# A decoder layer on eight cores: group 0's attention probabilities kept in fp32, one fp32 matmul per head

## The chip, the cores and the metric

One Trainium2 chip (trn2), all 8 cores. Each core works on 4 of the 32 batch rows; nothing is exchanged between cores. The time of a run is the device time of the slowest core in microseconds (us), from one launch. The kernel was run three times. The profile is of core 0, the slowest in the profiled execution.

## What is computed

For a batch row x of 128 tokens and width 512 the reference does three steps, each added to x:

1. x + L0(layernorm(x)): a layer with in- and out-projections (512 to 1536, 512 to 512), keys and values rotated, and a sum over the tokens of their normalised product.
2. x + cross attention. Queries are the normed x, 32 heads of width 16; keys and values are both the context (128 tokens, width 128, 8 groups of 16). Four heads share one group of keys and values.
3. x + a mixture of low-rank experts around an FFN (512 to 2048 to 512, two experts of eight for each token).

The change is in step 2:

```python
scores = jnp.einsum('bkgsd,bktd->bkgst', qh, kh) * scale
attn = jax.nn.softmax(scores, axis=-1) / DROPOUT
out = jnp.einsum('bkgst,bktd->bkgsd', attn, vh)
```

## The kernel before

All sizes are in the program, and each engine has its own list of instructions, written out by hand: PE (matmuls), DVE, ACT, POOL and SP (which issues all DMAs). The engines meet through semaphores only. A core's 4 rows are two groups of GB = 2 rows, group 0 and group 1; group 0 goes ahead, and parts of group 1's first layer are woven between the steps of group 0's attention.

**Precision.** Matmuls are exact to nearly fp32 by splitting: an fp32 operand is a high half (its fp16 value) plus a low half (what is left, in fp16), and a product is three fp16 matmuls, high x high, high x low, low x high. A high half is a copy on ACT or DVE, a low half a subtraction on DVE or POOL.

**Values.** `vst` holds the context of two rows, 128 tokens by 128, in fp32. `high_values` (ACT, L732) writes their high halves to `vx` and `low_values` (DVE, L1010) the low ones; `vx` also has a column of constants, so that the matmul gives the sum of the probabilities as its 17th column. Group 1's context is loaded into `vst` by SP (L486) once `low_values` of group 0 is through, and split again during the FFN of group 0.

**The softmax loop of a group.** It has 16 steps n = 0..15 (row b = n // 8, key group u = n % 8); one step is the four heads of a key group.
- `shifted_scores` (PE, L1549) is two matmuls of 256 columns (L1559) into one of two banks: the "pair" of the step. It waits for the exponentials of step n-2, which free the bank.
- `exps` (ACT, L753) takes the exponential of the bank, 128 x 512, into `ex[n % 4]` in fp32 (L760), a ring of RING = 4 buffers. It waits for the low half of step n-4.
- The high half `exh` is made by `high_exp` on ACT (L768) for even n, issued after the exponential of the next odd step, and by `split_exp` on DVE (L1049) for odd n. The low half `exl` is made by `low_exp` on POOL (L592) for even n and by `split_exp` on DVE (L1051) for odd n.
- `weigh_values` (PE, L1563) is issued LAG = 4 steps later. For each of the four heads it has three fp16 matmuls (L1582 to L1584), with the 128 x 128 probabilities as the loaded weights and 17, 16 and 17 columns of values streamed. So it is twelve weight loads and twelve matmuls.
- `divide_values` and `add_attention` (DVE, together `end_row`, L1191) follow each half row.

Beside the loop of group 0, at fixed steps, stand on PE `sum_tokens(1,1)` at n = 3 (L1478), the four chunks of `project_y(1,0)` at n = 12 to 15 (L1496, three matmuls of 512 columns each), `turn_h3(0,0)` at n = 17 (L1410, fp32 transposes), and behind it `project_y(1,1)` whole, then `adapter_and_router(0,0)`, `turn_h3(0,1)`. On ACT: `high_product(1,1)` at n = 0, `scale_q(1,0)` at n = 1, `high_weights` (L683, a piece of 128 x 2048) at n = 5, `scale_q(1,1)` at n = 7. On DVE: `low_product(1,1)` (L980) at n = 1, `low_weights` (L925) at n = 2 and 10, `split_qa`, `make_a`, the norm of row 0 (`stats_x2`, `make_h3`), and at the end `low_h3(0,1)` and `make_x1(1,1)` (L1000). The W2 loads on SP (L435 to L442) wait for `make_x1(1,1)`, as they go to memory that group 1's first layer uses until then; the first FFN steps of group 0 need ACT, which splits a W2 piece (L865) in front of them.

**Keys.** The keys are split once, stored to HBM in fp16 and spread from there by `spread_keys` (SP, L444): six DMAs for each group, issued after the store has landed; the constant rows (L478) go before them. The first scores for the maximum (`scores_for_max`, L1545) need them. `split_max` (L1039, L1040) ends each row of these.

**Other fp32 matmuls.** The kernel has two per group, `ones` x `drho` in `turn_routing` (L1607), 128 columns each.

Of the kernel before, what the change touches and what calls it, by code (L numbers as in the profile page):

```python
# [25 lines left out]
P = 128  # L26
# [72 lines left out]
def build(nc, x_d, keys_d, ctx_d, kconst_d, w_in_d, cols_d, b_kv_d, w_out_d, b_out_d,  # L99
          a1r_d, b_r_d, w1t_d, w2t_d, b2_d, b1t_d, a2t_d, b2t_d, rope_d, kd_d, out_d):  # L100
    ctx = ExitStack()
    with ctx:
        def sb(name, shape, dt=F32):
            return ctx.enter_context(nc.sbuf_tensor(name, shape, dt))
# [100 lines left out]
        kx = sb("kx", [P, GB, KVH, 2, P], F16)  # L205
        vst = sb("vst", [P, GB, P])
        vx = sb("vx", [P, GB, KVH, 2 * DH + 1], F16)
        Qx0 = sb("Qx0", [P, NH, SLOT], F16)
# [71 lines left out]
        kx_in = sig("keys_spread", 6, 16)  # L280
        v_in = sig("v_loaded", 1, 16)
        stats1 = sig("stats1_ready", GB)
        norm1 = sig("norm1_ready", 1)
# [149 lines left out]
        def _(sp):  # L433
# [38 lines left out]
            sp.dma_start(kd_d.rearrange("a b n t -> n a b t"), khl[:, :, :, :]).then_inc(s_kd, 16)  # L472
            sp.dma_start(vst[:, :, :], ctx_d[0:GB].rearrange("b t n -> t b n")).then_inc(v_in.sem, 16)

# [7 lines left out]
            for i in range(W_OUT + 6, BEFORE_W2):  # L482
                load_piece(i)

            sp.wait_ge(v_lo.sem, v_lo.count(0))
            sp.dma_start(vst[:, :, :], ctx_d[GB:2 * GB].rearrange("b t n -> t b n")).then_inc(v_in.sem, 16)  # L486

# [13 lines left out]
        def _(pool):  # L501
# [83 lines left out]
            def low_exp(g, b, u):  # L585
                n = KVH * b + u
                pool.wait_ge(ex_hi_a.sem, ex_hi_a.count(g, n // 2 + 1))
                if n >= RING:

                    pool.wait_ge(pv_done.sem, pv_done.count(g, n - RING + 1))  # L590
                i = n % RING
                pool.tensor_tensor(exl[i], ex[i], exh[i], ALU.subtract).then_inc(ex_lo_p.sem, 1)  # L592
# [50 lines left out]
            add_bout(1, 1)  # L643
            for n in range(0, GB * KVH, 2):
                low_exp(0, *divmod(n, KVH))
                if n == KVH + 4:
                    ffn_norm(0, 0)
            ffn_norm(0, 1)
            xc.end()
# [18 lines left out]
        def _(act):  # L668
# [63 lines left out]
            def high_values(g, b):  # L732
                act.wait_ge(v_in.sem, v_in.count(g))
                if g:

                    act.wait_ge(pv_done.sem, pv_done.count(g - 1, KVH * (b + 1)))
                act.activation(vx[:, b, :, 0:DH], vst[:, b, :].rearrange("p (g e) -> p g e", g=KVH), ACT.Copy, scale=SQ).then_inc(v_hi.sem, 1)
# [15 lines left out]
            def exps(g, b, u):  # L753
                n = KVH * b + u
                act.wait_ge(st_ps.sem, st_ps.count(g, n + 1))
                if n >= RING:

                    low = ex_lo_v if n % 2 else ex_lo_p
                    act.wait_ge(low.sem, low.count(g, (n - RING) // 2 + 1))
                act.activation(ex[n % RING], AB[1 + u % 2][:, :], ACT.Exp, scale=SCORE_SCALE / (SQ * SQ), bias=lnsa[:, :]).then_inc(ex_rdy.sem, 1)  # L760
# [80 lines left out]
            high_product(1, 0)  # L841
            high_values(0, 0)
            high_values(0, 1)
            second_queries(0, 0, 1)
# [5 lines left out]
            for n in range(GB * KVH):  # L850
                exps(0, *divmod(n, KVH))
                if n % 2:
                    high_exp(0, *divmod(n - 1, KVH))
                if n == 0:
                    high_product(1, 1)
                if n == 1:
                    scale_q(1, 0)
                if n == 5:
                    high_weights(W_OUT + 8)
                if n == 7:  # L860
                    scale_q(1, 1)
# [46 lines left out]
        def _(dve):  # L908
            dve.memset(ones[:, :], 1.0).then_inc(s_const, 1)
            dve.memset(vx[:, :, :, DH:DH + 1], SQ).then_inc(s_const, 1)  # L910
            dve.memset(lnsa[:, :], float(np.log(SA))).then_inc(s_const, 1)
            for e in range(NE):
# [97 lines left out]
            def low_values(g, b):  # L1010
                dve.wait_ge(v_hi.sem, v_hi.count(g, b + 1))
                dve.scalar_tensor_tensor(vx[:, b, :, DH + 1:], vst[:, b, :].rearrange("p (g e) -> p g e", g=KVH), SQ,
                                         vx[:, b, :, 0:DH], ALU.mult, ALU.subtract).then_inc(v_lo.sem, 1)
# [28 lines left out]
            def split_exp(g, b, u):  # L1042
                n = KVH * b + u
                dve.wait_ge(ex_rdy.sem, ex_rdy.count(g, n + 1))
                if n >= RING:

                    dve.wait_ge(pv_done.sem, pv_done.count(g, n - RING + 1))
                i = n % RING
                dve.tensor_copy(exh[i], ex[i]).then_inc(ex_hi_v.sem, 1)  # L1049
                dve.wait_ge(ex_hi_v.sem, ex_hi_v.count(g, n // 2 + 1))  # L1050
                dve.tensor_tensor(exl[i], ex[i], exh[i], ALU.subtract).then_inc(ex_lo_v.sem, 1)  # L1051
# [203 lines left out]
            for u in range(KVH):  # L1255
                take_max(0, 1, u)
                if u == 0:
                    first_queries(0, 0, 1)
                if u == 1:
                    low_product(1, 0)  # L1260
                if u in (2, 3):
                    low_values(0, u - 2)
                if u == 6:
                    make_a(1, 0)
# [4 lines left out]
            for n in range(GB * KVH):  # L1269
                if n % 2:  # L1270
                    split_exp(0, *divmod(n, KVH))
                if n == 1:
# [121 lines left out]
        def _(pe):  # L1394
# [168 lines left out]
            def weigh_values(g, b, u):  # L1563
                n = KVH * b + u
                if u == 0:
                    pe.wait_ge(v_lo.sem, v_lo.count(g, b + 1))

                    pe.wait_ge(max_done.sem, max_done.count(g))
                if u % 4 == 0 and b:

                    pe.wait_ge(on_rdy.sem, on_rdy.count(g, u // 4 + 1))
                low = ex_lo_v if n % 2 else ex_lo_p
                pe.wait_ge(low.sem, low.count(g, n // 2 + 1))
                high = ex_hi_v if n % 2 else ex_hi_a
                pe.wait_ge(high.sem, high.count(g, n // 2 + 1))
                for a in range(2):
                    for q in range(2):
                        at = (HPG * (u % 4) + 2 * q + a) * (DH + 1)
                        out = AB[3 + u // 4][:, at:at + DH + 1]
                        cs = slice((a * 2 + q) * P, (a * 2 + q + 1) * P)  # L1580
                        hi, lo = exh[n % RING][:, cs], exl[n % RING][:, cs]
                        mm(out, hi, vx[:, b, u, 0:DH + 1], start=True, stop=False, skip_group_check=True)  # L1582
                        mm(out[:, 0:DH], hi, vx[:, b, u, DH + 1:], start=False, stop=False, skip_group_check=True)
                        last = mm(out, lo, vx[:, b, u, 0:DH + 1], start=False, stop=True, skip_group_check=True)  # L1584
# [287 lines left out]
N_PCONST = 10  # L1872
N_CONST = 3 + NE
N_ROWS = 3
# [61 lines left out]
```

## Time and profile before

| | |
|---|---|
| median of 3 runs | 303.29 us (296.8, 303.29, 303.63) |
| span of the profiled execution, slowest core | 303.3 us (cores 292.2 to 303.3) |
| PE busy | 254.0 us (84%) |
| DVE busy | 213.6 us (70%) |
| ACT busy | 154.8 us (51%) |
| POOL busy | 108.0 us (36%) |
| chain that ended last, by engine | PE 49%, DVE 26%, issue 7%, POOL 7%, ACT 5%, DMA 4% |
| mean granted TensorE clock, core 0 | 0.834 |

The profile is one execution, recorded by the hardware profiler. Its own time is its span; it agrees with the median run. An engine's busy share is a mean over stages with different limits, so a change in one stage is read from the rows of that stage. PEld is TensorE's loading of weights, which runs beside its matmuls; a matmul's record begins when the engine takes it up and ends, by a model, when its last result is out, so consecutive ones overlap, and the distance of starts is what one costs. [...] `[x <-y]` at a row's end is idle time of the engine before it and what ended it.

### The profile page before, as it was taken

To read this page: it belongs to the slowest core of one execution; us is meant where nothing else is said; L and a number is where in the kernel's file an instruction comes from. 1 tells how busy PE (TensorE), PEld (TensorE's weight loads), DVE (VectorE), ACT (ScalarE), POOL (GpSimd) and SP (SyncE) were. 2 spreads that over 40 slices of the span, in tenths; PEclk is the share of its full clock that TensorE was granted. 3 is DMA by queue.
4 is the path that set the end of the run, shared out by engine and by line. 5 is a ranking of instruction groups with operands and counts; after the bars stand their busy time and mean duration, and the time that the engine had idled before them with its cause. 6 is when DMAs were issued, how large, how long until landed. Compare 5 with 4: busy or idle time off the path is not lost.

```text
span 303.3 us, 5677 instructions; the slowest of 8 cores (292.2 to 303.3 us)
## 1 busy us (share of the span) xinstructions
PE 254.0 (84%) x2130; PEld 161.3 (53%) x2130; DVE 213.6 (70%) x422; ACT 154.8 (51%) x298; POOL 108.0 (36%) x130
## 2 busy tenths in 40 slices
PE   7799778855455597779999999889799989999994
PEld 7645434444333343566777765455445655666651
DVE  2779968897859998786877688676944447433344
ACT  1688738662279740058685546656402354333340
POOL 1883962995706333200221113346500012111120
PEclk9999959995855566886888888888758999999998
DMA  6999495204022001195200000000000100000001
GB/s 170 291 267 247 93 277 137 88 0 138 2 73 82 0 20 36 32 257 175 95 0 2 0 3 0 0 2 3 2 35 0 37 1 2 0 0 2 0 3 69
DMA packets 15210, 20.05 MB, mean 66 GB/s; under 512 B 8272, under 2 KB 9296, under 8 KB 14544
## 3 DMA queue, kind: packets, MB, share of 16 engines
q1 hardware_dynamic: 15184, 19.70, 23.1%
q8 instruction: 17, 0.28, 0.4%
q14 instruction: 9, 0.07, 0.1%
HBM read 18.38 MB, written 1.31 MB: 65 GB/s over the span
## 4 chain that ended last, share of the span: by engine, by line
PE 49%; DVE 26%; issue 7%; POOL 7%; ACT 5%; DMA 4%; DVEq 0%; SPq 0%; POOLq 0%; ACTq 0%
PE bank L1626 13%; PE bank L1669 13%; PE bank L1632 4%; PE bank L1646 3%; PE bank L1521 3%; PE bank L1631 3%; DMA region_b<-in_w2t 3%; DVE w_in_and_w_out_then_w L925 2%; DVE negm L1032 2%; DVE w L925 2%; PE bank L1545 2%; PE bank L1496 2%; DVE ffn_scratch L1051 2%; DMA X<-in_x 2%; DVE Qx L1039 2%
## 5 line engine op out<-in xcount | busy, mean ns | idle before, releaser
L604 POOL TENSOR_TENSOR ffn_scratch<-ffn_scratch 128x256 f16<-128x256 f32 x32 | 23.3, 729 | 111.6 <-ACT ffn_scratch L792 111.6
L785 ACT ACTIVATE OUT<-bank,cols 128x256 f32<-128x256 f32 x64 | 29.9, 468 | 49.4 <-PE bank L1632 43.9
L1669 PE MATMUL bank<-w_in_and_w_out_then_w,hs 128*128 128x512 f16 x192 | 54.0, 420 | 0.4 <-issue 0.4
L1626 PE MATMUL bank<-xnT_then_h3T,w 128*128 128x256 f16 x384 | 52.6, 295 | 0.1
L1626 PEld LDWEIGHTS bank<-xnT_then_h3T,w 128*128 128x128 f16 x384 | 39.6, 105 | 9.9 <-issue 0.5
L1157 DVE TENSOR_TENSOR hs<-ffn_scratch,hs 128x256 f16<-128x256 f32 x32 | 19.8, 618 | 29.9 <-ACT hs L794 29.9
L1669 PEld LDWEIGHTS bank<-w_in_and_w_out_then_w,hs 128*128 128x128 f16 x192 | 17.6, 104 | 19.8 <-issue 10.3
L1032 DVE TENSOR_REDUCE negm<-bank 128x4 f32<-128x512 f32 x32 | 21.3, 684 | 7.7 <-PE bank L1545 7.6
L1631 PE MATMUL bank<-zT,lb1h 128*128 128x256 f16 x64 | 18.7, 293 | 2.4 <-ACT OUT L785 1.8
L1632 PE MATMUL bank<-zT,lb1l 64*128 64x256 f16 x64 | 18.7, 293 | 0.0
L592 POOL TENSOR_TENSOR qas<-EX,qas 128x512 f16<-128x512 f32 x8 | 11.0, 1377 | 20.3 <-ACT qas L768 20.3
L925 DVE SCALAR_TENSOR_TENSOR w_in_and_w_out_then_w<-region_b,w_in_and_w_out_then_w 128x1024 f16<-128x1024 f32 (+2 forms) x13 | 16.4, 1270 | 0.8 <-ACT w_in_and_w_out_then_w L683 0.8
L1147 DVE TENSOR_TENSOR ffn_scratch<-OUT,rhoB 128x256 f32<-128x256 f32 x32 | 13.3, 414 | 3.6 <-ACT OUT L785 3.6
L592 POOL TENSOR_TENSOR ffn_scratch<-QA,KV 128x512 f16<-128x512 f32 x8 | 12.4, 1553 | 9.1 <-ACT KV L768 9.1
L792 ACT ACTIVATE ffn_scratch<-ffn_scratch 128x256 f16<-128x256 f32 x32 | 13.0, 408 | 3.5 <-DVE ffn_scratch L1147 3.5
L683 ACT ACTIVATE w_in_and_w_out_then_w<-region_b 128x2048 f16<-128x2048 f32 (+2 forms) x9 | 12.9, 1430 | 3.6 <-DMA region_b<-in_w2t 3.0
L1404 PE MATMUL bank<-idb 128*128 128x128 f16 x166 | 13.0, 254 | 2.0 <-POOL idb L509 2.0
L1153 DVE SCALAR_TENSOR_TENSOR ffn_scratch<-OUT,ffn_scratch 128x256 f32<-128x256 f32 x32 | 13.6, 425 | 1.1
L760 ACT ACTIVATE EX<-bank,lnsa 128x512 f32<-128x512 f32 x16 | 10.8, 691 | 6.4 <-PE bank L1559 6.0
L760 ACT ACTIVATE QA<-bank,lnsa 128x512 f32<-128x512 f32 x16 | 10.7, 695 | 6.3 <-PE bank L1559 5.9
L1404 PEld LDWEIGHTS bank<-idb 128*128 128x128 f16 x166 | 12.5, 117 | 2.1 <-POOL idb L509 2.0
L772 ACT ACTIVATE xnT_then_h3T<-bank 128x512 f16<-128x512 f32 x4 | 2.4, 597 | 21.6 <-PE bank L1410 21.6
(232 smaller groups left out, 610.0 us busy)
## 6 DMA issues: line engine op xcount, KB each, us to landing
hs<-in_w1t SPq DMA_DIRECT2D x4, 1024.0 KB, 5.7
region_b<-in_w2t SPq DMA_DIRECT2D x4, 1024.0 KB, 9.3
X<-in_x SPq DMA_DIRECT2D x2, 512.0 KB, 6.8
hs<-in_w_in SPq DMA_DIRECT2D x2, 512.0 KB, 7.4
region_b<-in_w_in SPq DMA_DIRECT2D x2, 512.0 KB, 10.5
region_b<-in_w_out SPq DMA_DIRECT2D x1, 1024.0 KB, 18.7
region_b<-in_b1t SPq DMA_DIRECT2D x2, 512.0 KB, 5.7
out_x<-OUT SPq DMA_DIRECT2D x4, 256.0 KB, 2.1
```

The source lines that it names most:

```text
L592: pool.tensor_tensor(exl[i], ex[i], exh[i], ALU.subtract).then_inc(ex_lo_p.sem, 1)
L604: pool.tensor_tensor(t2s[:, s, 1, :], T2[:, s, :], t2s[:, s, 0, :], ALU.subtract).then_inc(t2_lo.sem, 1)
L760: act.activation(ex[n % RING], AB[1 + u % 2][:, :], ACT.Exp, scale=SCORE_SCALE / (SQ * SQ), bias=lnsa[:, :]).then_inc(ex_rdy.sem, 1)
L785: act.activation(out[:, c % 2, :], HB[g][c][:, 0:T], ACT.Gelu_apprx_tanh, bias=b1c[:, c:c + 1], scale=1.0 / (SX * SW)).then_inc(done.sem, 1)
L925: low = dve.scalar_tensor_tensor(lo[:, cs], staged(i, rows)[:, cs], scale, hi[0:rows, cs], ALU.mult, ALU.subtract)
L1032: dve.tensor_reduce(negm[:, b, HPG * u:HPG * (u + 1)], AB[3 + u % 2][:, :].rearrange("p (h t) -> p h t", h=HPG), AX.X, ALU.max, negate=Tru ...
L1157: dve.tensor_tensor(hs[:, 1, c, :], HS[:, c % 2, :], hs[:, 0, c, :], ALU.subtract).then_inc(hs_lo.sem, 1)
L1404: mm(bank[:, 0:P], idb[:, :], idb[:, :], start=True, stop=True)
L1626: mm(HB[g][c][:, 0:T], w1[:, wp, k, cs], h3T[:, xp, k, :], start=(k == 0 and (xp, wp) == PASSES[0]), stop=False, skip_group_check=True)
L1631: mm(HB[g][c][:, 0:T], lb1h[:, cs], zT[:, k, :], start=False, stop=False, skip_group_check=True)
L1632: return mm(HB[g][c][:, 0:T], lb1l[:, cs], zT[0:ER, k, :], start=False, stop=True, skip_group_check=True)
L1669: mm(bank[:, :], hs[:, xp, c, b * S:(b + 1) * S], w2[:, wp, c, :], start=(c == 0 and (xp, wp) == PASSES[0]), stop=False, skip_group_check= ...
```

## The change

Group 0 no longer splits its probabilities or its values. Its values are loaded by two DMAs (one a row) into a new fp32 buffer `vf`, as 8 groups of 17 numbers for each token, the 17th a constant 1 set by a memset; each piece of such a DMA is 64 bytes. `weigh_values` of group 0 has one fp32 matmul for each head, with the fp32 exponential `ex[n % 4]` as weights and 17 columns of `vf`. `exps` of group 0 waits for `weigh_values` of step n-4, which frees the ring's buffer. `vst` is loaded once, with group 1's context, early; `high_values` and `low_values` run for group 1 only. Group 1's loop is as before, with its semaphore counts taken from 0.

```diff
+        vf = sb("vf", [P, GB, KVH, DH + 1])
@@ SP
-            sp.dma_start(vst[:, :, :], ctx_d[0:GB].rearrange("b t n -> t b n")).then_inc(v_in.sem, 16)
+            for b in range(GB):
+                sp.dma_start(vf[:, b, :, 0:DH], ctx_d[b].rearrange("t (g e) -> t g e", g=KVH)).then_inc(vf_in, 16)
+            sp.dma_start(vst[:, :, :], ctx_d[GB:2 * GB].rearrange("b t n -> t b n")).then_inc(v_in.sem, 16)
...
-            sp.wait_ge(v_lo.sem, v_lo.count(0))
-            sp.dma_start(vst[:, :, :], ctx_d[GB:2 * GB].rearrange("b t n -> t b n")).then_inc(v_in.sem, 16)
@@ POOL
-            for n in range(0, GB * KVH, 2):
-                low_exp(0, *divmod(n, KVH))
-                if n == KVH + 4:
-                    ffn_norm(0, 0)
-            ffn_norm(0, 1)
+            for b in range(GB):
+                ffn_norm(0, b)
@@ ACT, exps
                 if n >= RING:
-                    low = ex_lo_v if n % 2 else ex_lo_p
-                    act.wait_ge(low.sem, low.count(g, (n - RING) // 2 + 1))
+                    if g:
+                        low = ex_lo_v if n % 2 else ex_lo_p
+                        act.wait_ge(low.sem, low.count(0, (n - RING) // 2 + 1))
+                    else:
+                        act.wait_ge(pv_done.sem, pv_done.count(0, n - RING + 1))
@@ ACT, lists
-            high_values(0, 0)
-            high_values(0, 1)
...
-                if n % 2:
-                    high_exp(0, *divmod(n - 1, KVH))
@@ DVE
+            dve.memset(vf[:, :, :, DH:DH + 1], 1.0).then_inc(s_const, 1)
...
-                if u in (2, 3):
-                    low_values(0, u - 2)
...
-                if n % 2:
-                    split_exp(0, *divmod(n, KVH))
@@ PE, weigh_values
+                    if g:
+                        pe.wait_ge(v_lo.sem, v_lo.count(0, b + 1))
+                    else:
+                        pe.wait_ge(vf_in, 16 * GB)
...
+                else:
+                    pe.wait_ge(ex_rdy.sem, ex_rdy.count(0, n + 1))
...
+                        if g == 0:
+                            last = mm(out, ex[n % RING][:, cs], vf[:, b, u, :], start=True, stop=True, skip_group_check=True)
+                            continue
```

## Rows read from the trace of the kernel before

**Rows 1.** Chain of work that ended last, end of group 0's softmax: start us, us, what
```profile
116.64 0.69 DVE ffn_scratch L1051
...
124.67 0.69 DVE X L1000
125.38 7.59 DMA region_b<-in_w2t
```

**Rows 2.** Windows: PE, PEld, DVE, ACT, POOL busy (count), granted clock, DMA share, GB/s
```profile
92.00:98.00 6.00, 3.34 (x56) 2.16 (x57) 5.97 (x5) 5.81 (x9) 3.81 (x3) 0.50 0.13 44
...
104.00:110.00 6.00, 5.62 (x61) 3.08 (x59) 5.93 (x6) 3.87 (x7) 2.91 (x3) 0.50 0.01 3
110.00:117.00 7.00, 4.03 (x62) 2.68 (x60) 6.34 (x12) 1.89 (x3) 3.25 (x4) 0.80 0.26 56
```

**Rows 3.** Windows of one line each: DVE L1049, DVE L1051, POOL L592, in this order
```profile
88.00:118.00 30.00, 4.30 (x8) 0.57 0.18 53
88.00:118.00 30.00, 8.05 (x8) 0.57 0.18 53
88.00:118.00 30.00, 11.78 (x8) 0.57 0.18 53
```

**Rows 4.** Timeline of PE in the loop: start us, us, line, operation, count, idle before
```profile
92.92 0.35 PE L1478 MATMUL bank<-ones,region_b 128*128 128x1 f16 x8 [2.23 <-DVE region_b L980]
93.13 0.59 PE L1559 MATMUL bank<-KV,kx 128*128 128x256 f16 x2
93.51 0.22 PE L1582 MATMUL bank<-vx,qas 128*128 128x17 f16 x1
...
93.88 0.59 PE L1559 MATMUL bank<-KV,kx 128*128 128x256 f16 x2
...
103.37 0.61 PE L1559 MATMUL bank<-ffn_scratch,kx 128*128 128x256 f16 x2 [2.87 <-ACT EX L760]
...
108.37 1.44 PE L1496 MATMUL bank<-w_in_and_w_out_then_w,region_b 128*128 128x512 f16 x3
...
111.75 0.95 PE L1496 MATMUL bank<-w_in_and_w_out_then_w,region_b 128*128 128x512 f16 x3
...
117.73 4.29 PE L1496 MATMUL bank<-w_in_and_w_out_then_w,region_b 128*128 128x512 f16 x12
```

**Rows 5.** Line L1607, the fp32 matmuls, core 0: duration ns min/median/max, first and last start
```profile
L1607 PEld LDWEIGHTS bank<-routing,ones x8: 192/204/224, 131.7 to 238.6; 128*128 128x128 f32 x8
L1607 PE MATMUL bank<-routing,ones x8: 275/308/422, 131.7 to 238.7; 128*128 128x128 f32 x8
```

**Rows 6.** Timeline, fp32 weight loads: L1607 on cores 0 and 6, L1410 on core 0
```profile
131.70 0.34 PEld L1607 LDWEIGHTS bank<-routing,ones 128*128 128x128 f32 x2
...
131.47 0.30 PEld L1607 LDWEIGHTS bank<-routing,ones 128*128 128x128 f32 x2 [0.17 <-DVE routing L1122]
...
122.57 0.21 PEld L1410 LDWEIGHTS bank<-idf,XN 128*128 128x128 f32 x2 [0.28 <-DVE XN L1072]
```

**Rows 7.** Timeline of ACT in the loop
```profile
95.61 1.90 ACT L683 ACTIVATE w<-hs 128x2048 f16<-128x2048 f32 x1
97.41 1.25 ACT L760 ACTIVATE QA<-bank,lnsa 128x512 f32<-128x512 f32 x2
```

**Rows 8.** Timeline of SP, PE, DVE and POOL around group 0's first scores
```profile
37.90 2.86 SPq L473 DMA_DIRECT2D vst<-in_ctx  x1
40.80 1.83 SPq L478 DMA_DIRECT2D kx<-in_kconst  x2
46.53 2.79 SPq L449 DMA_DIRECT2D kx<-keys_split  x6
...
54.85 0.60 PE L1545 MATMUL bank<-kx,KV 128*128 128x256 f16 x4
...
65.75 4.86 DVE L1039 TENSOR_SCALAR Qx<-negm 128x32 f16<-128x32 f32 x1
...
65.24 4.05 POOL L525 TENSOR_TENSOR w<-hs,w 128x2048 f16<-128x2048 f32 x1
```

More of the change, by code:

```diff
@@ L281, in build @@
         v_in = sig("v_loaded", 1, 16)
+        vf_in = sem("v_of_group0_loaded")
         stats1 = sig("stats1_ready", GB)
@@ L586, in low_exp @@
                 n = KVH * b + u
-                pool.wait_ge(ex_hi_a.sem, ex_hi_a.count(g, n // 2 + 1))
+                pool.wait_ge(ex_hi_a.sem, ex_hi_a.count(0, n // 2 + 1))
                 if n >= RING:
@@ L732, in high_values @@
             def high_values(g, b):
-                act.wait_ge(v_in.sem, v_in.count(g))
-                if g:
-                    act.wait_ge(pv_done.sem, pv_done.count(g - 1, KVH * (b + 1)))
+                act.wait_ge(v_in.sem, v_in.count(0))
                 act.activation(vx[:, b, :, 0:DH], vst[:, b, :].rearrange("p (g e) -> p g e", g=KVH), ACT.Copy, scale=SQ).then_inc(v_hi.sem, 1)
@@ L1010, in low_values @@
             def low_values(g, b):
-                dve.wait_ge(v_hi.sem, v_hi.count(g, b + 1))
+                dve.wait_ge(v_hi.sem, v_hi.count(0, b + 1))
                 dve.scalar_tensor_tensor(vx[:, b, :, DH + 1:], vst[:, b, :].rearrange("p (g e) -> p g e", g=KVH), SQ,
@@ L1049, in split_exp @@
                 dve.tensor_copy(exh[i], ex[i]).then_inc(ex_hi_v.sem, 1)
-                dve.wait_ge(ex_hi_v.sem, ex_hi_v.count(g, n // 2 + 1))
+                dve.wait_ge(ex_hi_v.sem, ex_hi_v.count(0, n // 2 + 1))
                 dve.tensor_tensor(exl[i], ex[i], exh[i], ALU.subtract).then_inc(ex_lo_v.sem, 1)
@@ L1565, in weigh_values @@
                 if u == 0:
-                    pe.wait_ge(v_lo.sem, v_lo.count(g, b + 1))
+                    if g:
+                        pe.wait_ge(v_lo.sem, v_lo.count(0, b + 1))
+                    else:
+                        pe.wait_ge(vf_in, 16 * GB)
                     pe.wait_ge(max_done.sem, max_done.count(g))
@@ L1571, in weigh_values @@
                     pe.wait_ge(on_rdy.sem, on_rdy.count(g, u // 4 + 1))
[L1572 to L1575, printed above, removed]
+                if g:
+                    low = ex_lo_v if n % 2 else ex_lo_p
+                    pe.wait_ge(low.sem, low.count(0, n // 2 + 1))
+                    high = ex_hi_v if n % 2 else ex_hi_a
+                    pe.wait_ge(high.sem, high.count(0, n // 2 + 1))
+                else:
+                    pe.wait_ge(ex_rdy.sem, ex_rdy.count(0, n + 1))
                 for a in range(2):
@@ L1872 @@
 N_PCONST = 10
-N_CONST = 3 + NE
+N_CONST = 4 + NE
 N_ROWS = 3
```

## The prediction

> **What bounds the kernel now.** The chain of waits [rows 1] comes first: it shows what the first softmax hands to the end. At its end stands make_x1(1,1) at 124.67 us; behind it SP may issue the W2 load, which takes 7.59 us, and only with it does the FFN of group 0 get going. Whatever moves that instruction moves the end by the same amount, since everything later is a chain of its own, which the change doesn't touch. So the question is when make_x1(1,1) ends.
>
> The windows by engine [rows 2] show who is full in the loop. From 92 to 98 DVE is busy 5.97 of 6 us and ACT 5.81, PE 3.34; from 104 to 110 DVE 5.93 and PE 5.62. [...] So DVE is the fullest, and PE, though it has idle time, comes close once the projections y(1,0) join it at step 12. The PE timeline [rows 4] shows the idle time: 2.23 us in front of sum_tokens, 2.87 us in front of a shifted pair at 103.37, and so on. The reader should also see in it how little the twelve small matmuls of one weigh_values take: pair at 93.13, first small one at 93.51, next pair at 93.88, so 0.37 us for twelve, 0.03 us each.
>
> **What goes.** Eight high copies (DVE L1049, 4.30 us) and eight low parts (DVE L1051, 8.05 us) leave DVE, and eight low parts (11.78 us) leave POOL [rows 3]. ACT loses eight high copies in the loop as well. That is 12.35 us off the fullest engine, inside a stretch of some 30 us. If nothing else changed, DVE would stop being the bound at once. Group 0's two low_values on DVE and its two high_values on ACT go as well; the max reductions around them wait for PE, for DVE and then for make_a, so I take 0 for it, 0.5 us of gain at the most. Group 1's split of the values needs its input early now; nothing waits for it, and its wait for pv_done goes: 0.
>
> **What comes on PE.** Each of the 16 weigh_values has 4 fp32 matmuls instead of 12 fp16 ones. The trace has real fp32 matmuls only in L1607: eight matmul records for the four matmuls of the two groups [rows 5], so an fp32 matmul is two weight loads and two matmul records. With 128 columns to stream the matmul hides the loads; with 17 columns the loads will be what counts, and their spacing has to be read where nothing streams yet, between the first two loads of a group. On core 0 (granted clock 0.81) two loads span 0.34 us, of which the last takes 0.22: 0.12 us apart. On core 6 (full clock) they span 0.30, less the 0.19 that is the shortest in rows 5: 0.11 us apart [rows 5, 6]. The loop runs at 0.50, where no such load stands. Bounds: 0.11 if the load doesn't care for the clock; 0.22 if all of it scales with it (0.11 at full clock, doubled). From full to 0.81 it grows by a tenth and not by a quarter, so most of it doesn't scale, and I take 0.13. The low outside bound is the fp32 transpose L1410, 0.21 for two loads of which the last is about 0.15: 0.06 us apart [rows 6]. One weigh_values then costs 8 x 0.13 = 1.04 us, where it was 0.37.
>
> **The sum on PE.** Pair 4 can start once exps 2 is done. Before, PE sat 2.23 us for the low product of row 1 on DVE until 92.92, and pair 4 came at 93.13 [rows 4]. Without the split of exps 1 in front of it, and without ACT's first high copy in front of scale_q, the product is early and exps 2 is what is late: about 92.1. From there PE has:
> - 16 weigh_values at 1.04: 16.6 us
> - 12 shifted pairs (4 to 15) at 0.38 (93.13 to 93.51): 4.6 us
> - 4 chunks of y(1,0). One is 1.44 us from first start to last end at the low clock [rows 4], less the 0.2 that the next operation overlaps: 1.24; four are 5.0 us
> - turn_h3(0,0), four transposes, about 0.6 us (an estimate from rows 6)
> - one stall: high_weights on ACT (1.90 us) stands between exps 5 and exps 6, and pair 8 waits for exps 6 (0.62 us, half of the 1.25 for two) [rows 7]: 0.4 us
>
> Together 27.2 us, so project_y(1,1) starts at 119.3, against 117.73 before: 1.6 us later. If the clock rises at 110 as before, two chunks are 0.49 shorter each (0.95 for 1.44 [rows 4]) and the last pairs a little: 0.4 later. PE is fuller, but its new records mostly load weights, and they are spread out; I keep both ends and take 1.2.
>
> **Behind it nothing catches up.** In both versions the order on PE is project_y(1,1) (4.29 us), adapter_and_router, turn_h3(0,1), then ACT's high part, DVE's low part and make_x1(1,1). DVE's end_row, statistics and make_h3 of row 1 fit beside the 4.29 us, as the last split of L1051 at 116.64 no longer delays them. So the 1.2 us arrives at the W2 load and at the end.
>
> **The added waits.** exps n (from 4 on) now waits for weigh_values n-4 instead of for a low part. Queued behind it on ACT are high_weights and scale_q(1,1). Between the end of weigh_values n-4 and pair n+2, which needs exps n, PE does a pair and a weigh_values, 0.38 + 1.04 = 1.42 us, while the exponential and its handing over take 0.70 + 0.3. Hidden by 0.4 us, as long as PE is the slow one. spread_keys(1) waits for the 16th pair, some 2 us later than before, and is not needed before the FFN has begun: 0. The extra memset runs before x is there: 0.
>
> **The DMAs.** Two loads of 1024 pieces of 64 bytes now stand on SP's queue ahead of the second vst load, the constant rows and spread_keys(0). The vst issue took 2.86 us, because it stood behind a DMA of 1024 pieces [rows 8]; I take the same for each: 5.7 us later. SP had been free from 42.6 (40.80 + 1.83 [rows 8]) to 46.53, where it waited for the stored keys. So spread_keys(0) starts up to 1.8 us late, is issued over 2.8 us until 51.1 and lands some 3 us later, at 54. The first scores start at 54.85. Hidden by under a microsecond; should it miss by 2, DVE's small split of the maxima still ends at 70.6, after 4.86 us beside a POOL subtraction of 4.05 us [rows 8] that doesn't hang on the scores, and this swallows the delay. 0, at worst 2 us. The vst load that stood alone at 88 is gone from there; nobody waited for it long.
>
> **Base.** The span of the profiled execution is 303.3 us, and the median of the three runs is 303.29 (296.8 to 303.63), so one sum serves for both: 303.3 + 1.2 = 304.5 us. About 2% (6 us) is what a measurement of this kernel can tell from no change.
>
> **Rivals.**
> A. The split comes off the path, and the fp32 loads are cheap. With 0.06 us as in the transposes a weigh_values is 0.48, PE's sum is 9.0 us shorter; some 2.5 of it come back as waits for ACT, which has sixteen exponentials, a weight piece and two scale_q in the same stretch: 6.5 less than the forecast, 298 us. For it: 12.35 us go from the fullest engine. Against: L1607 is the same kind of operation and shows twice the spacing. Chance 0.10.
> B. PE is so dense that its clock rises early in the loop, about 92 instead of 110. Pairs are 0.1 shorter twelve times, chunks 0.49 four times, and project_y(1,1) some 1.0: about 4 us less than the forecast's low-clock end, 301 us. For it: PE at 5.62 of 6 us from 104 on was followed by the rise at 110. Against: a loop of short matmuls stayed at 0.50 through 27 us. Chance 0.17.
> C. The other side: an fp32 load costs 0.22 at the low clock. A weigh_values is 1.76 us, 16 x 0.72 = 11.5 us more: 316 us. It decides in the loop from 0.17 us a load on, where 16 x 8 x 0.04 = 5 us are added to the 1.2 and 2% are reached. For it: nothing in the trace shows such a load at this clock. Against: from full clock to 0.81 it grows too little. Chance 0.11.
> D. An fp32 matmul with 17 columns is four loads, not two. A weigh_values is 16 x 0.13 = 2.08 us, 16 x 1.04 = 16.6 us more than forecast: 321 us. Against: L1607 has two load records for each matmul [rows 5]. Chance 0.03. [...]
> E. The keys miss the first scores and nothing swallows it: 2 us, 306.5. Chance 0.04.
> That the change doesn't do what it says can't be: the split is gone from the instruction lists.
>
> The forecast (302 to 308) has 0.55. Faster by over 2% (under 297.2): about half of A, and B and A together, 0.09. Slower by over 2% (over 309.4): C, D, and the forecast's own tail with a load of 0.15 to 0.17, 0.19. Within 2%: 0.72. The range goes from 298.5 (A's value nearly in) to 311.
>
> **What would show it.** Right: L1607-like loads of weigh_values in group 0 come 0.12 to 0.14 us apart, eight to a unit; PE is busy nearly all of 92 to 119; DVE has idle time there and its waits name PE; exps waits for weigh_values; project_y(1,1) starts between 118 and 120. Wrong: the loop ends before 116 (A, B: look at the spacing and the granted clock), the loads are 0.2 apart or sixteen to a unit (C, D), or the first scores start after 55.5 (E).

## The result, and the profile after

The changed kernel takes 310.62 us (median of 4 runs, 308.73 to 311.55), the kernel before 303.09 beside it (4 runs, 296.8 to 303.63): ratio 1.0398, 95% interval 1.0266 to 1.053. The ratios, here and below, are of fast runs alone, those in which no die ran clearly longer at a lower clock. The change is slower by 7.5 us of medians; the forecast was 304.5. The profiled execution took 308.73 us, with core spans of 301.8 to 306.9 us (first to last instruction). The page of the profile is of core 2; the rows here are of core 0, as before, unless they name another core.

The chain that ended last has one pattern for the whole loop. Changed kernel, core 0: start us, us, what
```profile
91.53 0.59 ACT QA L759
...
92.17 0.61 PE bank L1551 x2
92.77 1.52 PE bank L1580 x8
94.29 0.43 PE bank L1551 x2
94.72 1.52 PE bank L1580 x8
...
109.86 1.28 PE bank L1488 x3
...
120.83 3.23 PE bank L1580 x16
124.05 0.93 PE bank L1402 x4
124.98 3.23 PE bank L1580 x16
128.21 3.81 PE bank L1488 x12
...
134.22 0.69 DVE X L996
134.93 8.48 DMA region_b<-in_w2t
```

L1551 is the shifted pair, L1580 the fp32 weigh_values, L1488 project_y, L1402 turn_h3, L996 make_x1. Where [rows 1] had DVE's low parts, every piece from 92.17 on is PE's: 0.43 us for a pair, 1.52 for the eight records of a weigh_values, nothing between. The W2 load is issued at 134.93, where [rows 1] had 125.38.

Windows of the changed kernel, core 0, columns as in [rows 2]:
```profile
92.00:98.00 6.00, 5.83 (x30) 5.64 (x31) 1.98 (x6) 3.04 (x5) 0.00 (x0) 0.50 0.05 22
104.00:110.00 6.00, 6.00 (x32) 5.64 (x30) 3.59 (x7) 2.10 (x4) 0.00 (x0) 0.50 0.01 3
110.00:117.00 7.00, 7.00 (x29) 4.82 (x28) 0.62 (x2) 1.92 (x3) 0.74 (x2) 0.50 0.00 0
123.00:129.00 6.00, 6.00 (x28) 5.44 (x29) 1.38 (x3) 0.60 (x1) 0.00 (x0) 0.50 0.00 0
```

Against [rows 2], DVE fell from 5.97 to 1.98 us and from 5.93 to 3.59: the split is gone, as meant. PE rose from 3.34 to 5.83 and from 5.62 to all of 6.00, and its granted clock (a share of full speed) is 0.50 in every window, where 110 to 117 had 0.80 before.

The records of L1580 and who waited for them (core 2), and one weigh_values among the weight loads (core 2):
```profile
L1580 PEld LDWEIGHTS bank<-vf,EX x64: 332/333/337, 93.7 to 124.9; 128*128 128x128 f32 x64
...
  DVE rl L1053: 18.3, 4
  ACT QA L759: 8.4, 5
  ACT EX L759: 8.0, 5
```
```profile
95.62 1.82 PEld L1580 LDWEIGHTS bank<-vf,EX 128*128 128x128 f32 x8
97.18 0.32 PEld L1551 LDWEIGHTS bank<-KV,kx 128*128 128x128 f16 x2
97.57 0.76 PEld L1580 LDWEIGHTS bank<-vf,QA 128*128 128x128 f32 x3
```

Eight loads span 1.82 us, of which the last takes 0.333: they start (1.82 - 0.333) / 7 = 0.212 us apart. One step is 97.57 - 95.62 = 1.95 us. 128 records in two groups of 64 are two for each of the 64 heads. DVE and ACT, full before, now wait for L1580; ACT's exponentials do so by the added wait.

**Two measures.** The W2 load is issued at 125.0 to 126.7 us on the eight cores of before (mean 125.7) and at 133.8 to 137.7 after (mean 135.5): the loop costs 9.8 us. Behind it the two profiled executions differ in something that the change doesn't touch. Windows of before, then after, both core 0:
```profile
160.00:200.00 40.00, 38.34 (x325) 25.23 (x325) 30.52 (x56) 21.77 (x50) 11.77 (x12) 0.81 0.01 1
```
```profile
160.00:200.00 40.00, 37.26 (x363) 26.65 (x360) 36.05 (x69) 26.79 (x58) 10.64 (x13) 1.00 0.01 2
```

TensorE was granted 0.81 on cores 0 to 5 of before for 30 to 63% of the time behind the W2 load, and on no core after. So core 0 rose only from 303.3 to 304.9 us, and core 6, which had no such stretch in either, from 292.2 to 306.1. Since such stretches come and go from execution to execution, below I also give the median span of the cores whose mean granted clock shows none of them (0.885 or more; 0.86 or more for kernels with a long low-clock loop; called clear cores here). It is 293.6 and 293.9 us for the kernel before on the two chips of the experiments, and 305.05 for the changed kernel in its first four runs. By this measure the change costs 11 us.

### The profile page after: what moved, and what is told of

Its sections match the earlier page's. It is cut to its first block, busy times and chain, and to the rows that moved or that the text cites. A ratio compares the mean times of both kernels' runs of the same rounds, so it can differ in the third digit from the quotient of the medians.

```text
span 306.9 us, 5481 instructions; the slowest of 8 cores (301.8 to 306.9 us)
## 1 busy us (share of the span) xinstructions
PE 259.6 (85%) x2066; PEld 177.2 (58%) x2066; DVE 200.2 (65%) x405; ACT 149.9 (49%) x288; POOL 97.5 (32%) x122
## 3 DMA queue, kind: packets, MB, share of 16 engines
HBM read 18.38 MB, written 1.31 MB: 64 GB/s over the span
## 4 chain that ended last, share of the span: by engine, by line
PE 54%; DVE 16%; POOL 9%; ACT 8%; issue 7%; DMA 4%; DVEq 0%; SPq 0%; ACTq 0%; POOLq 0%
PE bank L1670 11%; PE bank L1627 10%; PE bank L1580 8%; PE bank L1488 5%; PE bank L1633 3%; DMA region_b<-in_w2t 2%; PE bank L1551 2%; PE bank L1647 2%; PE bank L1513 2%; DMA X<-in_x 2%; PE bank L1537 2%; PE bank L1632 2%; PE bank L1437 2%; PE bank L1453 2%; DVE w_in_and_w_out_then_w L921 2%
## 5 line engine op out<-in xcount | busy, mean ns | idle before, releaser
L1670 PE MATMUL bank<-w_in_and_w_out_then_w,hs 128*128 128x512 f16 x192 | 49.8, 394 | 0.6 <-DVE w_in_and_w_out_then_w L921 0.6
L1627 PE MATMUL bank<-xnT_then_h3T,w 128*128 128x256 f16 x384 | 47.7, 277 | 0.1
L1627 PEld LDWEIGHTS bank<-xnT_then_h3T,w 128*128 128x128 f16 x384 | 37.4, 99 | 7.8 <-issue 0.7
L1153 DVE TENSOR_TENSOR hs<-ffn_scratch,hs 128x256 f16<-128x256 f32 x32 | 20.7, 645 | 28.7 <-ACT hs L793 28.4
L1670 PEld LDWEIGHTS bank<-w_in_and_w_out_then_w,hs 128*128 128x128 f16 x192 | 16.7, 100 | 17.7 <-issue 2.1
L517 POOL TENSOR_TENSOR nrm<-mv,small 128x1 f32<-128x1 f32 x8 | 1.8, 230 | 63.4 <-DVE mv L932 63.4
L1632 PE MATMUL bank<-zT,lb1h 128*128 128x256 f16 x64 | 17.8, 277 | 2.7 <-ACT OUT L784 2.0
L1580 PEld LDWEIGHTS bank<-vf,EX 128*128 128x128 f32 x64 | 14.6, 333 | 0.8 <-issue 0.3
L1580 PEld LDWEIGHTS bank<-vf,QA 128*128 128x128 f32 x64 | 14.5, 333 | 0.4
L1149 DVE SCALAR_TENSOR_TENSOR ffn_scratch<-OUT,ffn_scratch 128x256 f32<-128x256 f32 x32 | 13.6, 425 | 1.1
L1053 DVE RECIPROCAL rl<-bank 128x16 f32<-128x16 f32 x8 | 2.0, 254 | 18.3 <-PE bank L1580 18.3
```

The costliest lines, as they stand in the source:

```text
L1153: dve.tensor_tensor(hs[:, 1, c, :], HS[:, c % 2, :], hs[:, 0, c, :], ALU.subtract).then_inc(hs_lo.sem, 1)
L1580: last = mm(out, ex[n % RING][:, cs], vf[:, b, u, :], start=True, stop=True, skip_group_check=True)
L1627: mm(HB[g][c][:, 0:T], w1[:, wp, k, cs], h3T[:, xp, k, :], start=(k == 0 and (xp, wp) == PASSES[0]), stop=False, skip_group_check=True)
L1632: mm(HB[g][c][:, 0:T], lb1h[:, cs], zT[:, k, :], start=False, stop=False, skip_group_check=True)
L1670: mm(bank[:, :], hs[:, xp, c, b * S:(b + 1) * S], w2[:, wp, c, :], start=(c == 0 and (xp, wp) == PASSES[0]), stop=False, skip_group_check= ...
```

## The experiments

My theory after the result (**1**): PE sets the step of the loop, by eight fp32 weight loads of 0.213 us at the lower clock; DVE's split was the bound before and its removal is worth something. Rivals: the exponential's new wait on the ring of four buffers, or the DMAs, hold the loop (**2**); and, inside the first, that only the low clock makes the loads dear (**1a**). "W2" is the issue of the W2 load, over the eight cores of a profile.

### One fp16 matmul per head

From the changed kernel; `exh` and the new `vh` are fp16. It leaves out the low halves of group 0's probabilities and of its values; the ring's wait and the DMAs stay.

```diff
-act.activation(ex[n % RING], ...)
+act.activation(ex[n % RING] if g else exh[n % RING], ...)
...
+dve.tensor_copy(vh[:, :, :, :], vf[:, :, :, :])
...
-last = mm(out, ex[n % RING][:, cs], vf[:, b, u, :], ...)
+last = mm(out, exh[n % RING][:, cs], vh[:, b, u, :], ...)
```

> This kernel leaves out the low halves of group 0's probabilities and values: exps writes fp16, and each head has one fp16 matmul; the ring wait for weigh_values stays. Theory 1 (PE's fp32 weight loads bound the loop): a step of the loop is no longer set by PE's 1.95 us; the W2 load goes out at about 118 to 120 us against 125 to 127 before and 134 to 138 after the change; the whole is 5 to 8 us faster than before. Rival (the new wait of exps for weigh_values, or the DMAs of 64-byte pieces, cost the time): it stays as late as after the change, W2 at 134 or later, and slower than before by 5 to 8 us.

Measured: 289.81 us (286.94 to 302.04), ratio 0.9576 (0.9459 to 0.9693); W2 113.2 to 115.6; clear cores 283.5. Chain of this kernel, core 5:
```profile
94.34 0.70 ACT qas L761
...
95.08 0.61 PE bank L1556 x2
95.69 0.10 PE bank L1585 x4
95.79 0.48 PE bank L1556 x2
```

With the same ring wait and the same DMAs the loop is 21 us shorter than in the changed kernel. Rival 2 falls. The four fp16 loads take 0.10 us where eight fp32 ones took 1.52, and the chain now goes through ACT's exponentials (L761). It gained more than I had expected (W2 at 118 to 120): the split held the loop up by 11 us and not by 6. It is gone as a whole here, ACT's copies, POOL's low parts and eight of the twelve small matmuls with DVE's part, so the 11 us are the price of all of it. That DVE's part was what counted is read from the chain of the kernel before: from 84 to 117 us on core 0, L1049 and L1051 of DVE have 8.8 us in it, ACT's copies (L768) and POOL's low parts (L592) none. One of these pieces:
```profile
96.30 1.53 DVE ffn_scratch L1051
```

### The fp32 matmuls, with all halves still made

From the kernel before; nothing of the split is taken away, its results just aren't read in group 0.

```diff
+sp.dma_start(vf[:, b, :, 0:DH], ...)
...
+if g == 0:
+    act.wait_ge(pv_done.sem, pv_done.count(0, n - RING + 1))
...
+if g == 0:
+    last = mm(out, ex[n % RING][:, cs], vf[:, b, u, :], ...)
+    continue
```

> The kernel before with the fp32 matmuls of group 0 alone: all the high and low halves are still made, and nothing reads group 0's on PE. Theory 1: PE hides the whole split, W2 goes out at 134 to 138 us as after the change, time as after the change (308 to 312). Rival (what the removal of the split gave is hidden in the result, and the fp32 matmuls cost more than the whole difference): W2 at 140 us or later, time 314 or more.

Measured: 311.67 us (310.46 to 313.01), ratio 1.0405 (1.0307 to 1.0503); W2 135.2 to 137.7; clear cores 306.8. Window of this kernel, core 5:
```profile
104.00:110.00 6.00, 6.00 (x33) 5.80 (x32) 5.44 (x6) 3.17 (x7) 1.94 (x2) 0.50 0.00 0
```

DVE is busy 5.44 us again, and PE is as full as in the changed kernel. Beside these fp32 matmuls the whole split is nearly free (306.8 against 305.05); beside fp16 ones it costs 11 us. The change took the first bound away and put a larger one in its place.

### The clock raised by other matmuls

From the changed kernel: fp16 matmuls of 128 columns, whose results nobody reads, 40 ahead of the loop, 24, 16, 12 and 12 in its first steps, then 4 a step.

```diff
+keep_warm(AB[0], 40)
...
+keep_warm(AB[0], (24, 16, 12, 12)[n] if n < LAG else (4 if n <= 16 else 0))
```

> The kernel after the change with extra fp16 matmuls of 128 columns whose results are not read: 40 ahead of the loop, 24, 16, 12, 12 in its first four steps and 4 in each later one. Theory 1a (an fp32 weight load takes 256 cycles of TensorE's granted clock): where the granted clock is 1.0, the loads come 0.107 us apart instead of 0.213, and a step takes about 0.22 + 0.22 + 0.8 = 1.2 us instead of 1.95; if the clock is granted for the whole loop, W2 goes out at about 125 to 128 us and the whole is 8 to 11 us faster than after the change. Theory 1b (the load has a fixed time of its own): 0.213 at any clock, a step is 2.0 us or more, W2 at 138 or later. If the clock stays at 0.50 in spite of the extra matmuls, a step is 2.4 us and the run tells nothing on 1a against 1b.

What the run decides between is a load whose time goes with the granted clock and one whose time doesn't; how many cycles it is, as theory 1a puts it, no run shows.

Measured: 313.91 us (312.74 to 315.32), ratio 1.0467 (1.038 to 1.0554); W2 137.1 to 141.4. Weight loads of this kernel, core 7, then the one idle stretch of PE there, then the windows:
```profile
94.03 0.97 PEld L1580 LDWEIGHTS bank<-vf,EX 128*128 128x128 f32 x8
...
100.41 1.83 PEld L1580 LDWEIGHTS bank<-vf,EX 128*128 128x128 f32 x8
```
```profile
99.71 0.59 PE L1551 MATMUL bank<-ffn_scratch,kx 128*128 128x256 f16 x2 [0.66 <-ACT QA L759]
```
```profile
92.00:98.00 6.00, 6.00 (x83) 5.88 (x80) 3.07 (x6) 4.34 (x8) 0.00 (x0) 1.00 0.11 42
98.00:104.00 6.00, 5.34 (x36) 5.00 (x34) 3.50 (x6) 4.23 (x8) 0.00 (x0) 0.57 0.00 0
104.00:110.00 6.00, 6.00 (x34) 5.61 (x35) 1.10 (x2) 1.49 (x3) 0.00 (x0) 0.50 0.00 0
```

1a holds: in the stretch at full clock the eight loads span 0.97 us, in the stretch at 0.50 the same eight span 1.83. Over all cores, 277 loads at clock 1.00 start 0.112 us apart (median), 635 at 0.50 start 0.213. The W2 load alone would have spoken for a load with a fixed time (138 us or later was its sign), since the extra matmuls cost time as well and the clock wasn't granted for the whole loop: it went down between 98.8 and 101.7 us on the eight cores. PE was never idle longer than 0.7 us around it. On core 7 it fell at 98.8 us, before the idle stretch above (99.05 to 99.71), and it stayed down through windows in which PE is busy 6.00 of 6 us.

### fp32 matmuls alone, at the start of the kernel

From the changed kernel: 24 fp32 matmuls of 17 columns in place of 24 of the 36 fp16 ones that keep PE busy behind the first transposes.

```diff
-keep_warm(AB[0], WARM_UP[1])
+for _ in range(24):
+    mm(AB[0][:, 0:DH + 1], idf[:, :], ones[:, 0:DH + 1], start=True, stop=True)
+keep_warm(AB[0], 12)
```

> The kernel after the change with 24 fp32 matmuls of 17 columns (128 x 128 fp32 weights) in place of 24 of the 36 warming matmuls behind the first two transposes, where the granted clock is 1.0. Theory 1a: two records a matmul, loads 0.107 us apart. Theory 1b: 0.213 us apart. My prediction's reading: 0.11.

Measured: 317.72 us in its one run. Timeline of PE in this kernel, core 0, then its windows:
```profile
12.93 8.68 PE L1712 MATMUL bank<-ones,idf 128*128 128x17 f32 x48
```
```profile
11.00:14.00 3.00, 2.02 (x19) 1.99 (x19) 2.62 (x4) 1.82 (x5) 2.84 (x6) 1.00 1.02 336
14.00:16.00 2.00, 2.00 (x15) 2.00 (x14) 1.74 (x8) 1.82 (x3) 2.00 (x1) 0.67 1.02 392
16.00:18.00 2.00, 2.00 (x11) 2.00 (x11) 1.78 (x2) 1.76 (x4) 2.00 (x2) 0.50 1.06 352
```

At clock 1.00 the loads start 0.112 us apart (16 of them, core 0), at 0.50 0.213 (358, all cores): 1a again. On core 0 the stream starts at clock 1.00, which falls to 0.50 at 14.7 us, within it, with PE and its loads busy all the time. PE had been idle for 1.99 us up to 11.98, but in the changed kernel it was idle for 2.58 us up to 12.49, and with fp16 matmuls behind the transposes core 0 stayed at 1.00 there. On the other seven cores the clock was at 0.50 by 13.0 us and stayed so until 25.6 to 30.0 us, behind the whole stream; in the changed kernel the cores that dip there are back at 1.00 by 16.0. So PE kept busy by such matmuls alone didn't hold the clock up here; that the same keeps it down in the loop is my inference from this, with which the loop's own windows agree (PE 6.00 of 6 at 0.50). The first scores start at 62 to 67 us, against 53.3 to 58.1 in the changed kernel; what this delay shows beyond the lower clock wasn't taken apart.

### fp16 probabilities, values in two halves

From the kernel before: the exponential of group 0 writes fp16, its two products with the values' high and low halves remain. It leaves out the low halves of group 0's probabilities alone.

```diff
-act.activation(ex[n % RING], ...)
+act.activation(ex[n % RING] if g else exh[n % RING], ...)
...
+if g == 0:
+    mm(out, hi, vx[:, b, u, 0:DH + 1], start=True, stop=False, ...)
+    last = mm(out[:, 0:DH], hi, vx[:, b, u, DH + 1:], start=False, stop=True, ...)
+    continue
```

> Probabilities of the first group fp16, written by the exponential itself, values in high and low halves as before, two fp16 matmuls per head; the low halves of the first group's probabilities are left out. My theory (in the kernel before, VectorE's splitting of the probabilities sets the step; it can go without any fp32 matmul): the W2 load is issued 113 to 117 us in (before 125.0 to 126.7), as in the run with one fp16 matmul per head, since TensorE has 0.2 us more a step in idle time; time 286 to 293 us, ratio 0.95 to 0.97. Rival (the waits on the score buffers or the DMA queue set the step, and halving the values once had its share): W2 at 120 us or later, ratio above 0.98.

Measured: 295.66 us (292.45 to 297.0, 14 runs) against 304.36 (17 runs), ratio 0.9897 (0.9856 to 0.9937); W2 114.5 to 115.7; clear cores 285.1 against 293.9. The loop came out as expected (W2 at 113 to 117), the ratio did not: 0.95 to 0.97 was expected, and above 0.98 was the rival's sign. In all 14 runs at least one core had a mean clock of 0.85 or less, so a stretch at 0.81, and the ratio sets them against runs of before that had none; the medians of all runs stand at 0.971, the clear cores at 0.970. What the edit does to the loop is settled; how often it meets the 0.81 clock isn't.

### Four of the sixteen steps in fp32

From the kernel before: steps 1, 3, 5 and 7 of group 0 weigh in fp32, DVE's split of these is left away (two memsets of one column signal in its place), the other twelve steps are unchanged; `vf` is loaded behind the keys.

```diff
+IN_FP32 = (1, 3, 5, 7)
...
+whole = g == 0 and n in IN_FP32
...
+if whole:
+    last = mm(out, ex[n % RING][:, cs], vf[:, b, u, :], ...)
+    continue
```

> Four of the first group's sixteen steps of weighing (n = 1, 3, 5, 7) in fp32, the other twelve with halves. My theory (fp32 costs only by TensorE becoming the bound): VectorE is spared some 6 us of splitting, TensorE gets 4 x (1.52 - 0.37) = 4.6 us, which its idle time of the loop takes; W2 load 121 to 123 us in (before 125.0 to 126.7), time 3 to 4 us below the kernel before, ratio 0.985 to 0.992. Rival (any fp32 step is a loss, as the scores behind it come late and VectorE then idles): W2 at 126 us or later, ratio 1.00 to 1.02.

Measured: 304.04 us (302.18 to 304.69) against 304.36, ratio 1.0163 (1.0043 to 1.0282); W2 122.7 to 124.4 (mean 123.5); clear cores 292.4 against 293.9. The chain shows one such step at 1.53 us, core 7:
```profile
93.94 1.53 PE bank L1601 x8
```

A partial miss. The W2 load is 2.2 us earlier, so a few fp32 steps do fit into PE's idle time and the rival, that any fp32 step is a loss, falls; it is less than the 3 to 4 us expected. In the time nothing can be told: the ratio lies on the other side of 1 (0.985 to 0.992 was expected), and all four runs had cores with a stretch at 0.81.

### Two of four heads left out

From the changed kernel: group 0 weighs only two of the four heads of a step, the others' matmuls are left out.

```diff
+if g == 0 and q:
+    continue
```

> The changed kernel, with two of each step's four heads not weighed in the first group (their matmuls are left out): half of the fp32 loads. My theory (TensorE's loads set the step, 1.95 us after the change): a step falls by 4 x 0.213 = 0.85 us to about 1.1 us, until ScalarE or VectorE becomes the bound; W2 load 116 to 123 us in, against 133.8 to 137.7 after the change. Rival (the wait of the added exponentials on the score buffers, or the DMAs, holds the step): W2 at 130 us or later.

Measured: 300.02 us in its one run; W2 117.8 to 121.1. Chain, core 3:
```profile
93.49 0.43 PE bank L1551 x2
93.92 0.67 PE bank L1582 x4
94.59 0.43 PE bank L1551 x2
```

Half the loads, 1.10 us a step instead of 1.95, and W2 16 us earlier. 1.52 - 0.67 = 0.85 us is four loads of 0.213: between eight loads and four the price of a step falls by the loads alone. Sixteen steps make 13.6 us of that; besides, the clock rose at 106.9 to 111.0 us here, as in the kernel before (108.0 to 111.4), and at 129.5 to 134.8 in the changed one. The first load of a unit is hidden behind the pair ahead of it: in the changed kernel, core 0, eight loads start at 94.30 us, while the chain has the pair from 94.29 to 94.72 (7 x 0.213 = 1.49, 3 x 0.213 = 0.64, 0.03 each above it).

### The changed kernel again, and the keys first

The changed kernel itself on the second chip, and once with its two `vf` transfers issued after `spread_keys(0)`.

```diff
-for b in range(GB):
-    sp.dma_start(vf[:, b, :, 0:DH], ...)
...
 spread_keys(0)
+for b in range(GB):
+    sp.dma_start(vf[:, b, :, 0:DH], ...)
```

> The changed kernel itself, on the same chip as the others. If the loop's cost is 9 to 12 us and the rest is unchanged: 308 to 312 us, ratio 1.02 to 1.04; W2 load 133 to 138 us in. If the difference seen at first was partly one of chips or of the clock behind the loop: a ratio below 1.02 at the same W2 time.

> The changed kernel with the two transfers of the fp32 values issued after the keys' are spread, not ahead of them. If their 8.9 us on SyncE's queue are what made the first scores late on three of the eight cores (57 to 58 us in, waits of 1.0 to 2.35 us) : all first scores at 53.5 to 56.5 us. If that delay is swallowed before the loop, as I hold: first shifted scores at 84 to 88 us as before, step of the loop 1.95 us, W2 load at 133 to 138 us, so 0 to 1 us in the time. Rival (the keys' delay is part of the cost): W2 load 2 us or more earlier than in the changed kernel, at 132 to 135 us.

Measured, the first: 313.65 us (309.03 to 315.12), ratio 1.0436 (1.0236 to 1.0636), W2 133.8 to 136.6, clear cores 305.1 against 293.9. The W2 time is as expected; the ratio is a little above the 1.02 to 1.04, the median above 312. The second: 309.94 and 323.39 us in its two runs, of which the longer had cores 6 and 7 at mean clocks of 0.805 and 0.793 against 0.88 on the others; the shorter is profiled, W2 133.9 to 136.4. SyncE's queue around the keys, in the changed kernel (core 2), then with the keys first (core 2):
```profile
40.32 8.93 SPq L476 DMA_DIRECT2D vf<-in_ctx  x2
...
51.38 3.05 SPq L451 DMA_DIRECT2D kx<-keys_split  x6
```
```profile
49.19 2.80 SPq L451 DMA_DIRECT2D kx<-keys_split  x6
52.03 1.31 SPq L485 DMA_DIRECT2D vf<-in_ctx  x2
```

The first scores start at 53.3 to 56.1 us with the keys first, against 53.3 to 58.1, and the first shifted scores at 84.3 to 87.8 against 85.0 to 88.0. On average the first scores are 0.8 us earlier with the keys first, and W2 moves by 0.2 us (135.5 to 135.3), within the spread: what delay the transfers cause is mostly gone before the loop.

## Why the prediction was wrong

**What holds.** The W2 load is what the loop hands on. The split on DVE was the bound before (without the whole split: 11 us). Pair 4 starts at 92.17 us, forecast 92.1. An fp32 matmul is two loads and two records (128 load records for the 64 heads); the four loads of rival D stand in no run. The chunks were taken at 1.24 us and took 1.28. The exponentials' new wait stays hidden: the chain never passes through it. PE is busy nearly all of the loop.

**The step that failed** is the size of one term in the sum on PE: "From full to 0.81 it grows by a tenth and not by a quarter, so most of it doesn't scale, and I take 0.13." A load is 0.213 us at 0.50, 0.134 at 0.81 (median, in the kernel with two of four heads) and 0.112 at full clock. These three fit 0.011 us plus 0.101 us divided by the clock, an estimate: nine tenths of a load scale. The trace of before held this already. The prediction read the gap between the first two loads of L1607, 0.118 us on core 0; the two gaps behind it are 0.134 us each, while at full clock on core 6 all three are 0.109 to 0.112. All four loads of a group, before core 0, before core 6, and two of four heads core 2 (0.81 there):
```profile
131.70 0.61 PEld L1607 LDWEIGHTS bank<-routing,ones 128*128 128x128 f32 x4
```
```profile
131.47 0.52 PEld L1607 LDWEIGHTS bank<-routing,ones 128*128 128x128 f32 x4 [0.17 <-DVE routing L1122]
```
```profile
108.14 0.62 PEld L1582 LDWEIGHTS bank<-vf,QA 128*128 128x128 f32 x4
```

Less the last load (0.22, 0.19 and 0.22 us), the three gaps are 0.13, 0.11 and 0.13 us each. That the matmuls of L1607 stream 128 columns doesn't matter for it at 0.81, as the third row, with 17 columns, gives the same. Why the first gap at 0.81 is the shorter one, no run shows. Less than 0.02 us (0.118 for 0.134) decided the extrapolation to 0.50, which was the whole question. Both ends of the bracket (0.11 and 0.22) were right, the choice between them wasn't. The sum, core 0, from 92.1 or 92.17 to project_y(1,1):

| term | forecast | measured |
|---|---|---|
| 16 weigh_values | 16.6 | 12 x 1.52 + 2 x 3.23 = 24.7 |
| 12 pairs | 4.6 | 0.61 + 11 x 0.43 = 5.3 |
| 4 chunks | 5.0 | 4 x 1.28 = 5.1 |
| turn_h3(0,0) | 0.6 | 0.93 |
| stall for ACT | 0.4 | 0 |
| sum | 27.2 | 36.0 |

Of the 8.8 us between the sums 8.1 come from the loads. A small step behind the sum missed as well: project_y(1,1) starts 10.5 us later than before (128.21 for 117.73), but the W2 load 9.6, so 0.9 us were caught up where nothing was to be. Rival C had the mechanism and nearly the place (1.76 us for a weigh_values, measured 1.52 as the first load hides); it had a chance of 0.11. Its 316 us is above the median of 310.62, partly for that hidden load, and partly for the clock behind the loop: the base of 303.3 us contained stretches at 0.81 that the changed kernel's first runs didn't have. That the median still lies inside the forecast's range (up to 311) is owed to this and not to the working: 303.3 us and the 11 us of the clear cores would be 314.

The time of a load has to be scaled by the granted clock: 0.112 us at full clock, 0.134 at 0.81, 0.213 at 0.50. fp16 loads cost far less: four matmuls with their loads take 0.10 us at clock 0.50 (the kernel with one fp16 matmul per head, chain above), where the eight fp32 loads took 1.52.

**The clock.** The forecast left two chunks 0.49 us shorter "if the clock rises at 110 as before" as an end, and rival B had an early rise, from a fuller PE. PE became fuller than either had it, and the clock stayed at 0.50 from end to end, until 129.5 to 134.8 us on the eight cores (before: 108.0 to 111.4). The runs with the extra matmuls and with fp32 matmuls alone show why such a step is to be doubted: a PE busy with fp32 loads neither raised the clock (0.50 for the 36 us of the loop) nor held it (from 1.00 to 0.50 at 14.7 us, within the stream, on core 0).

**The transfers.** Two `vf` issues were priced at 5.7 us and took 7.1 to 8.9 on the eight cores. The price came from the 2.86 us of the `vst` issue, put down to the DMA of 1024 pieces ahead of it. The runs don't bear that cause out: behind two such transfers, in the changed kernel, the `vst` issue took 0.71 us (49.29, core 2), and with the keys first, behind the keys' store as before, 4.20. First scores after 55.5 us (the sign given for rival E) came on four of eight cores, against two in the kernel before. The delay was swallowed where the prediction said: on core 0 the first scores came at 57.51 us, 2.7 later than before, and DVE's small split of the maxima (L1035) still ended at 70.8, forecast 70.6. The first shifted scores start at 86.4 us on average, before at 86.5.

**What stays open.** Clear cores are 11 us slower, the W2 load is 9.8 us later. From the issue of W2 to the end, cores 6 and 7 of before take 167.1 and 171.2 us, and the eight cores after 168.0 to 171.3, with a mean of 169.2 in both; so the profiled executions show no loss behind W2, and with only two such cores before, where the rest comes from stays open. Nor is it shown what brings the 0.81 stretches, and so how much of the measured ratio of any of these kernels belongs to them.

## What to carry to other kernels

Before an fp16 split is replaced by fp32 matmuls, count weight loads against columns: with 17 columns the fp32 matmul was two full loads here (0.213 us each at clock 0.50) and nothing else, and its price must be taken at the clock of the stretch in which it will run. Where the nearest rows are at another clock and leave "scales" and "doesn't scale" both open, the sum has to be made at both ends, and the range must hold both with their weight. And a price that hangs on hundredths of a microsecond is read from all gaps of a group, not from the first. What gained here was dropping the probabilities' low half altogether (fp16 from the exponential, W2 10.6 us earlier), which is a choice of precision and not of schedule.

## What the hardware showed that I hadn't expected

- A 128 x 128 fp32 weight load starts every 0.213 us at granted clock 0.50 and every 0.112 us at 1.00, with 0.134 at 0.81, two per fp32 matmul.
- The granted clock fell from 1.00 to 0.50 inside a stream of fp32 matmuls of 17 columns with PE busy throughout (core 0), and in the loop of another kernel on core 7 just before an idle stretch of 0.66 us; in the changed kernel it stayed at 0.50 for the 36 us of the loop, with PE busy all of nearly every window.
- Two transfers made of 64-byte pieces held SyncE's queue for 8.93 us while others were under way (DMA share 0.96 from 40 to 49 us), and for 1.31 us some 12 us later. The small pieces aren't shown to be the cause: with the keys first, the one `vst` transfer of 512-byte pieces in their old place took 4.20 us on core 2, about as much as each of them.
- A third value of the granted clock, 0.81, appeared behind the loop on some cores of some executions: on cores 0 to 5 in the profile of before, 30 to 63% of the time, none on cores 6 and 7, which are of the same die as cores 4 and 5 (60 and 63%).
